# Moving the read of the probability image from the scalar queue to the sync queue

### Which function is being tuned?

```python
OFFSETS = sorted(set(range(33)) | {48, 64, 96, 128, 192, 256, 384, 512, 768, 1024, 1536})   # 44
def attn(x):                       # x is 2 x 8192 x 1024, 16 heads of 64
    q, k, v = heads(x @ qkv_w.T + qkv_b)
    qs = einsum('bhnd,od->bhno', q, scale_embed)
    for i, o in enumerate(OFFSETS):
        lg = (q * shift(k, o)).sum(-1) / 8 * (1 + qs[..., i]) + pos_bias[i]
        logits.append(where(pos >= o, lg, -1e30))
    p = softmax(stack(logits))
    out = sum(p[..., i] * shift(v, o) for i, o in enumerate(OFFSETS)) * if_gain
    return (out * sigmoid(x @ gate_w.T + gate_b)) @ out_w.T + out_b
x = x + layernorm(attn(layernorm(x)))
x = x + layernorm(ffn(layernorm(x)))   # a complex linear map, 1024 to 1024
```

### What does the change do?

The three reads of `psp_img` in `stage_B2` are issued on the sync queue and count on its semaphore; their explicit wait for the scatter is left to the wait that a new batch makes. In `stage_A` two variables are renamed.

```diff
-                        src = bass.AP(t[f"rimg{gi}"], roff, [[8 * w + 16, 128], [1, 33 * 8]])
-                        dst = bass.AP(band[slot][:].tensor, half * 8, [[CW, 128], [16, 33], [1, 8]])
+                        bsrc = bass.AP(t[f"rimg{gi}"], roff, [[8 * w + 16, 128], [1, 33 * 8]])
+                        bdst = bass.AP(band[slot][:].tensor, half * 8, [[CW, 128], [16, 33], [1, 8]])
...
         for ib in range(NB):
             src = bass.AP(t["psp_img"], ibase + ib * 128 * 2048, [[2048, 128], [1, 2048]])
             dst = pspsb[:, ib * 2048:(ib + 1) * 2048]
-            rd = S("scalar", lambda e, _o=dst, _i=src: e.dma_start(out=_o, in_=_i),
-                   (psp_wr[qt], pv_tok.get((qt - 1, 7))), ("AQ", 16), batch=("pr", qt))
+            rd = S("sync", lambda e, _o=dst, _i=src: e.dma_start(out=_o, in_=_i),
+                   (pv_tok.get((qt - 1, 7)),), ("SQ", 16), batch=("pr", qt))
         psp_rd[qt] = rd
```

More of the change, by code:

```diff
@@ L563, in stage_A @@
                     if gi == 0:
-                        src = bass.AP(t[f"rimg{gi}"], roff, [[8 * w + 16, 128], [1, 33 * 8]])
-                        dst = bass.AP(band[slot][:].tensor, half * 8, [[CW, 128], [16, 33], [1, 8]])
-                    else:
[L567 to L570, removed]
+                        bsrc = bass.AP(t[f"rimg{gi}"], roff, [[8 * w + 16, 128], [1, 33 * 8]])
+                        bdst = bass.AP(band[slot][:].tensor, half * 8, [[CW, 128], [16, 33], [1, 8]])
+                    else:
+                        bsrc = bass.AP(t[f"rimg{gi}"], roff, [[8 * w + 16, 128], [8 * ds, ns], [1, 8]])
+                        bdst = bass.AP(band[slot][:].tensor, sb_ * 16 + half * 8, [[CW, 128], [16, ns], [1, 8]])
+                    brd_tok[(qt, rwidx)] = S("scalar", lambda e, _o=bdst, _i=bsrc: e.dma_start(out=_o, in_=_i),
                                              (rw, band_used.get(qt - 2)), ("AQ", 16), batch=("brd", qt))
```

### What did one profiled run look like?

How to read it: one execution, slowest core, us unless ns; L and a number is a source line. 1 busy time by engine, 2 the same in 40 slices (tenths; PEclk the granted TensorE clock), 3 DMA queues, 4 the chain that set the end, 5 groups by cost and what they waited for, 6 DMA issues and landing times.

```text
span 3270.1 us, 18470 instructions; the slowest of 8 cores (3254.6 to 3270.1 us)
## 1 busy us (share of the span) xinstructions
PE 803.1 (25%) x4872; PEld 379.9 (12%) x4872; DVE 1039.4 (32%) x1142; ACT 864.5 (26%) x952; POOL 311.1 (10%) x267
## 2 busy tenths in 40 slices
PE   0158665565200110111111111011101340001440
PEld 0123222222100000000000000000000120000220
DVE  1420110000144344443444434443445124223124
ACT  1543221122122332223222232223322133003333
POOL 1100000000010101110111101111012000120000
PEclk9999997687555555555555555555555675555665
DMA  2322112232322122211222122221222323001123
GB/s 74 107 52 20 10 14 52 53 58 66 100 44 62 50 43 56 57 53 40 57 56 57 50 43 56 61 58 50 38 60 61 81 71 126 20 5 58 39 84 122
DMA packets 396199, 184.99 MB, mean 57 GB/s; under 512 B 342880, under 2 KB 354160, under 8 KB 396096
## 3 DMA queue, kind: packets, MB, share of 16 engines
q10 hardware_dynamic: 205696, 68.63, 9.1%
q1 hardware_dynamic: 147568, 82.54, 8.0%
q0 software_dynamic: 42832, 32.64, 5.8%
HBM read 111.73 MB, written 78.32 MB: 58 GB/s over the span
## 4 chain that ended last, share of the span: by engine, by line
DMA 37%; DVE 19%; ACT 17%; PE 16%; issue 8%; SPq 1%; ACTq 1%; DVEq 1%; POOL 0%; POOLq 0%
DMA band<-rimg 8%; DMA rimg<-rbuf 7%; PE kqps L325 7%; ACT rbuf L539 6%; DVE rbuf L538 4%; DMA psp_img<-Pb 3%; DVE bandx L582 3%; DVE scr L579 2%; DMA qtok<-qts 2%; PE pvps L476 2%; PE genps L523 2%; PE opps L752 2%; PE fps L899 2%; DMA ktok<-wcol 2%; DMA q_img<-qtmp 2%
## 5 line engine op out<-in xcount | busy, mean ns | idle before, releaser
L523 PE MATMUL genps<-kfm,qsl 64*128 64x160 f16 (+2 forms) x768 | 90.7, 339 | 1435.9 <-DMA band<-rimg 906.9
L538 DVE CAST rbuf<-genps 128x640 f16<-128x640 f32 (+2 forms) x96 | 332.0, 3459 | 284.0 <-PE genps L523 138.2
L325 PE MATMUL kqps<-y1fm,wcol 128*128 128x512 f16 x1408 | 372.0, 421 | 53.3 <-ACT qtmp L367 31.2
L539 ACT CAST rbuf<-genps 128x640 f16<-128x640 f32 (+2 forms) x96 | 332.1, 3459 | 153.0 <-DMA psp_img<-Pb 64.2
L523 PEld LDWEIGHTS genps<-kfm,qsl 64*128 64x128 f16 x768 | 41.9, 118 | 1498.8 <-issue 1498.4
L481 ACT ACTIVATE outfl<-pvps,bvifg 64x128 f16<-64x128 f32 x128 | 46.4, 363 | 638.1 <-PE pvpsB L476 629.2
L489 DVE TENSOR_TENSOR outfl<-outfl,accTb 128x128 f16<-128x128 f16 x128 | 37.6, 294 | 533.1 <-ACT outfl L484 385.6
L325 PEld LDWEIGHTS kqps<-y1fm,wcol 128*128 128x128 f16 x1408 | 144.0, 106 | 236.1 <-issue 119.6
L662 POOL TENSOR_TENSOR acch<-vtok,Pb 128x1024 f16<-128x1024 f16 x16 | 30.2, 1889 | 1201.7 <-DMA rimg<-rbuf 1178.5
L476 PE MATMUL pvps<-pspsb,vtok 128*64 128x128 f16 x384 | 111.9, 412 | 42.8 <-DMA pspsb<-psp_img 28.1
L599 ACT ACTIVATE t2b<-t2b 128x736 f32<-128x736 f32 x16 | 13.1, 816 | 378.0 <-DVE t2b L596 377.9
(11 more groups left out here) (122 smaller groups left out, 1463.4 us busy)
## 6 DMA issues: line engine op xcount, KB each, us to landing
pspsb<-psp_img ACTq DMA_DIRECT2D x48, 512.0 KB, 4.8
x1r<-x_img ACTq DMA_DIRECT2D x32, 512.0 KB, 3.2
xt<-xs POOLq DMA_DIRECT2D x28, 512.0 KB, 3.8
rimg<-rbuf SPq DMA_DIRECT2D x32, 416.0 KB, 2.4
rimg<-rbuf SPq DMA_DIRECT2D x32, 384.0 KB, 2.5
rimg<-rbuf SPq DMA_DIRECT2D x32, 320.0 KB, 2.3
xres<-xs ACTq DMA_DIRECT2D x16, 512.0 KB, 3.5
x_img<-x1t SPq DMA_DIRECT2D x16, 512.0 KB, 2.6
```

The source lines that it names most:

```text
L325: e.matmul(_o, _s, _m, start=_st, stop=_sp),
L523: e.matmul(_o, _s, _m, start=True, stop=True, tile_position=_tp), waits, ("TS", 1))
L538: cpf = (lambda e, _o=pout, _i=pin: e.tensor_copy(_o, _i)) if eng == "vector" else \
L539: (lambda e, _o=pout, _i=pin: e.copy(_o, _i))
```

### How fast was the old version?

| | |
|---|---|
| time, median of 2 | 3276.47 us (3271.72 to 3281.23) |
| profiled execution | 3272.04 us, span of the slowest core 3270.1 us |
| spans of the cores | 3254.6 to 3270.1 us |
| busy, share of the span | PE 25%, DVE 32%, ACT 26%, POOL 10% |
| chain that ended last | DMA 37%, DVE 19%, ACT 17%, PE 16%, issue 8% |
| PE's L523 (scores) idle before, released by band<-rimg | 906.9 of 1435.9 us |
| pspsb<-psp_img | x48, 512.0 KB, 4.8 us to landing |

### What happened to the run time?

The edit cost 3.4% of the run time.

| | before | after |
|---|---|---|
| median | 3279.26 us (10 runs) | 3393.5 us (11 runs) |
| ratio, 95% interval | | 1.0343 [1.0306, 1.038] |
| span of the profiled core | 3270.1 us | 3384.4 us |
| distance of two transposes of the sums, median of 15 | 104.0 us | 110.4 us |

A forecast was written before the change was run, and what follows sets the result against it. The prediction took the middle stage as bound by latency, a serial chain in each of sixteen query tiles. Its costs of 39, 22 and 17 us summed to 78 us, giving 3,350 us, range 3,312 to 3,382.

The forecast's parts named there:

- The value matmuls behind the scatter: Start of each middle-stage tile: value matmuls wait for the previous tile's scatter of P; 2.8 us times fourteen tiles, 39 us.
- No gain to be had: Score matmuls' waits for band reads stay untouched; the moved reads were off the steady-state chain, so little can be gained.
- The end of the stage: After tile 14: last scatter, value matmuls, read, GpSimd and transpose, overlapped before, run one after another; about 17 us once.
- The last band read beside the image reads: Tile end: three 512 KB reads start with the last band read; sharing estimated at 1.5 us per tile, 22 us.
- VectorE and GpSimd: Products after the last band read: GpSimd's wait for the read was forecast only at the stage's end, with no per-tile term.

### Why was the prediction right in part and too small?

**The cause, in one sentence.** The move of the three image reads from the scalar to the sync queue cost 112 us, not because of the queue they are issued on, but because of whom their shared count makes wait (the value matmuls for the scatter, GpSimd for the reads) and because they start 2 us earlier, beside the last band read: with the reads on the sync queue, on a semaphore of their own and held back until the last band read has landed, the kernel took 0.9991 times the time of before, [0.9969, 1.0014].

**The value matmuls behind the scatter: right.** The prediction had 2.8 us a tile, since two head pairs of value matmuls, and the evictions behind them, no longer run while the previous tile's P is scattered. It was 2.9 us: from the scatter's six writes to the gather writes 11.4 instead of 8.5. That wait alone, added to the kernel before, made it take 1.0137 times as long, 45 us, and the matmuls then started where the scatter landed, after 6.98 us idle.

**No gain to be had: right.** The score matmuls kept their waits for the band reads (856.3 us instead of 906.9 on the page), since their own token is in the scalar queue's count. That the reads left the scalar queue freed nothing on the chain; the run that took the two costs away, with the reads still off that queue, was no faster than before.

**The end of the stage: right.** The prediction had the last scatter, value matmuls, image read, GpSimd's sums and transpose one after the other, about 17 us once; 18.6 were measured (50.6 instead of 32.0 us from the last scatter to the last merge). The runs divide it: with GpSimd's wait for the reads taken away it was 38.4 us, so 12.2 of it are that wait. With the value matmuls' wait alone added to the kernel before it was 38.7, so 6.7 are that one.

**The last band read beside the image reads: the term that was mis-sized.** The prediction took 1.5 us a tile for it, "an estimate, 22 us in all". The read went from 1.76 to 3.78 us, 2.0 a tile, 28 in all. With the reads at the same place but on a count of their own the kernel took still 1.0169 times as long, 55 us on 3276; when they also waited for the band read, 2 us later, it was as fast as before. That they start together is thus shown to be the cause; whether it is their traffic that slows the band read is not. The Trainium skill, "DMA: Bandwidth & Descriptors", section "Issuing engines are not separate DMA queues", says that DMAs started by different engines run on the same 16 DMA engines and interleave; this trace is in keeping with that, with 1.76 us for the band read alone and 3.78 beside 1.5 MB of reads.

**VectorE and GpSimd: the step that failed, because it was left out.** Between the last band read and the softmax, VectorE computes the products of the far offsets (`scr`, then `pvv` and `ptv`) while GpSimd adds up its own part of the sums. The prediction followed the reads' count to GpSimd's first product only at the end of the stage, and put its effect in the other tiles at nothing. In every full tile that product now started 2.5 us after VectorE's first (in the kernel before 1.9 us ahead of it), so GpSimd's last sums fell on VectorE's `ptv` product: 2.95 instead of 1.23 us, and 1.5 us a tile over the whole block, 21 us in fourteen tiles (18 by the means, since in two tiles of the kernel before the first `scr` already took over 2.2 us). Letting GpSimd start early again didn't bring it back, because VectorE was still 2 us late: `ptv` was 1.23 us, and the first `scr` product 2.56. The distance of two tiles fell by 0.5 us only.

The traces show what a meeting costs. A VectorE product with two inputs that starts while a GpSimd addition or product is running ends when that instruction has ended, and a little more: 0.54 to 0.56 us later for `scr` and for VectorE's sum of `pvv` and `ptv`, and 1.08 us later for the products with P. On the profiled cores of the six kernels there are 324 cases in which GpSimd had 0.2 us or more to go, and all are like this. So `ptv`, begun 1.05 us into an addition that took 2.91, waited for nearly 1.9 us. It works the other way too: the addition itself took 2.91 instead of 2.11 us, because it had begun while VectorE's `pvv` product was running. What cost was that the two engines were shifted against each other, and that shift goes back to the later band read as much as to GpSimd's wait. With both undone `scr` took 0.69 us and `ptv` 1.23. The Trainium skill, "GPSIMD Engine Reference", section "1. Specifications", has GpSimd's SBUF interfaces shared with VectorE, with contention for VectorE instructions with two SBUF inputs; the traces agree, since the products with two inputs went from 0.69 to 2.62 us and the reduction `bandx`, with one, stayed at 1.22 us beside them.

**The sum.** Forecast were 39 + 22 + 17 = 78 us; measured in the trace 41 (2.9 x 14) + 28 (2.0 x 14) + 21 (1.5 x 14) + 18.6 = 109. The 31 us that were missing are the 21 of VectorE's products, the 6 of the band read and some 4 of the other two terms. With the 21 the forecast would have been 99 us, about 3,375. The range ended at 3,382 us and didn't hold the measured 3393.5. The two profiled spans differ by another 5 us, which arise before the changed stage starts, in code that is the same.

**What stays open.** The two parts, run apart, come to 45 us (the value matmuls' wait) and 55 us (the early reads on a count of their own); the 12 us of GpSimd's wait at the end are in neither, and together they make 112. That this closes so well is partly luck: the intervals of the two are 13 and 17 us to either side, and with the early reads the meetings of VectorE and GpSimd are others than in the changed kernel. No run had GpSimd's wait alone, so the 21 us are read from the trace and not from a run of their own.

### What carries over to other kernels?

When every DMA of a queue counts on one semaphore, moving a transfer to another queue moves all its consumers to that queue's count: list for each consumer what else the new count holds at its point of emission, in the steady state and at the end of the loop. A large read that is off the critical path should start after the small read that is on it, whichever queue issues it; 2 us of delay made the difference here. Where two engines hinder each other, a delay of one moves the collision to other instructions, so the later engine's whole block is to be timed, not one instruction, and in more than one tile: when the starts are nearly equal, as with the early reads here, some tiles meet and some don't.

### What was not expected of the hardware?

- VectorE's product of two fp16 tiles of 128x1024 took 0.69 us when GpSimd was idle, 0.87 to 1.10 where it began with 0.3 to 0.6 us of one of GpSimd's instructions left, and 2.2 to 2.65 where it began within 0.25 us of the start of one, a product or an addition. In all of these its end lay 0.54 to 0.56 us behind the end of GpSimd's instruction: VectorE waited for the whole of it. The `ptv` product went from 1.23 to 2.95 in the same manner.
- GpSimd waits likewise: an addition of 2.11 us took 2.63 when it began 0.03 us after VectorE's `scr`, while `scr` kept its 0.69. Which of two nearly equal starts comes first decides which engine loses, and by how much.
- A band read of small elements, 1.76 us alone, took 3.78 beside three reads of 512 KB that were issued at the same time on another queue, while those reads took no longer than before (4.6 against 4.8 us to landing).
